# A graph and expert layer: third-part sums accumulated in PSUM through an identity matmul, fourth-part products made by GpSimd

## What was changed

For each tile of part 2, TensorE first multiplies the sums so far with the identity into the two banks, and the tile's matmuls accumulate on them; ScalarE copies the banks back, as it does for part 1, in place of VectorE's two adds. `DUE_AT` spreads the 75 sums more evenly over the chunks. In the last pipeline VectorE still makes the one-hots of part 3, and from the third tile on GpSimd multiplies them with the nine factors, in an unrolled loop with the inverse roots that it already made; the loop of the roots is unrolled with it.

```diff
--- before.py
+++ after.py
@@ -48,7 +48,7 @@
 PIECES = 4
 LATE = 12
 SUMS = [(p, t) for t in range(NT) for p in (0, 1)] + [(2, t) for t in range(NT)]
-DUE_AT = dict(zip(range(LATE, CHUNKS + 1), (0, 6, 12, 18, 24, 30, 36, 43, 50, 54, 58, 62, 66, 70, 75)))
+DUE_AT = dict(zip(range(LATE, CHUNKS + 1), (0, 5, 11, 16, 22, 27, 33, 38, 44, 49, 55, 60, 65, 70, 75)))
 SL_RING = 4
 BASE_MAX = (NT - 1) * L
 MREC = 2 * D
@@ -326,6 +326,14 @@
...
@@ -285,7 +285,7 @@
         names = """turns ld_idx ld_dsti set_v ld_w1 ld_bn2 ld_w0 ld_w ld_late dup_set zfill zfill2 zeros_set msets consts tbl_out v
             xn_ready xn_read xt_sb pr_ps tab_v tab_sb  x_up pt_ps pt_sb
             oh_ready rank_done rank_read base_ready base_set rel_v rel_ready near_ps abs_v pick_v gx_ps gx_read flds_v flds_a place_v rank_v pos_ready sum_in sum_ps spill_set
-            sl_oh sl_ohs sl_ps sl_cp sl_add x_b oh_w ohs_ready agg_ps agg_sb
+            sl_oh sl_ohs sl_ps sl_cp x_b oh_w ohs_ready agg_ps agg_sb
             nx_ready up_ps left_sb up_sb red_sb n1_ps n1_read ln_m ln_e ln_r ln_v sil_in tanh_out sil_out th_ps th_sb y_ps y_read
             xf_ready tx_ps tx_sb h_ps h_sb hr_ps hr_sb g4_ps g4_sb g_ps g_read
             ex_in ex_out rt_v rk_ps rows_out prob_rdy prob_out vals_rdy hot_rdy list_ps ids_rdy moe_rdy
@@ -326,6 +326,14 @@
                     for lag, run, over in quarter:
                         if 0 <= n - lag < NT + over:
                             run(n - lag, (n - lag) % 2)
+
+        def hot_of(dst_, small, numbers, slots, rows):
+
+            first_ = (small[0:rows, :, :], slots[0:rows, :, R_LOC:R_LOC + 1].broadcast_to([rows, TB, W]),
+                      numbers[0:rows, :].unsqueeze(1).broadcast_to([rows, TB, W]), ALU.is_equal)
+            second = (dst_[0:rows, :, :, :], small[0:rows, :, :].unsqueeze(2).broadcast_to([rows, TB, PLANES, W]),
+                      slots[0:rows, :, R_FAC:R_FAC + PLANES].unsqueeze(3).broadcast_to([rows, TB, PLANES, W]), ALU.mult)
+            return first_, second
 
         def due(c):
             return range(DUE_AT[c], DUE_AT[c + 1]) if c >= LATE else ()
@@ -534,7 +542,24 @@
                     spill_gather(c)
                 roots(2 * NT)
 
-            choose(gp, lambda: roots(NT + 2), general)
+            def nines(t, par):
+                _, nine = hot_of(ohs[par], oh6[par], iota_w, ring[t % RING], L)
+                gp.wait_ge(ld_ring[t % RING], 16 * (t // RING) + 16)
+                gp.wait_ge(s["oh_w"], t + 1)
+                gp.wait_ge(s["agg_ps"], 2 * (t - 1))
+                gp.tensor_tensor(*nine).then_inc(s["ohs_ready"], 1)
+
+            def root(i, par):
+                gp.wait_ge(s["ln_m"], 2 * i + 2)
+                gp.tensor_scalar(v2[:, :], mv2[:, :, 1], LN_EPS, None, ALU.add).then_inc(s["ln_e"], 1)
+                gp.wait_ge(s["ln_e"], i + 1)
+                gp.tensor_tensor(r2[:, :], v2[:, :], minus_half[:, :], ALU.pow).then_inc(s["ln_r"], 1)
+
+            def products(t, par):
+                if t >= 2:
+                    nines(t, par)
+
+            choose(gp, lambda: stages((((-1, products, 0), (3, root, 2)),)), general)
 
             gp.wait_ge(s["rows_out"], 16 * NT)
             for par in range(2):
@@ -634,7 +659,7 @@
             def copy_sums(n):
 
                 part, t = SUMS[n]
-                if part == 1:
+                if part:
                     act.wait_ge(s["sl_ps"], n + 1)
                     for k in range(2):
                         done = act.activation(agg[:, 4 * t + 2 * k:4 * t + 2 * k + 2, :, :].rearrange("p q s w -> p (q s w)"),
@@ -891,17 +916,18 @@
                 if part == 0 and t:
                     pe.wait_ge(s["sl_cp"], t)
                 if part == 2:
-                    if t:
-                        pe.wait_ge(s["sl_add"], 2 * t)
-                    else:
-                        pe.wait_ge(s["sl_cp"], NT)
+                    pe.wait_ge(s["sl_cp"], NT + t)
+                    for k in range(2):
+                        nc.tensor.matmul(ps[3 + k][:, 0:2 * BW], ident[:, :],
+                                         agg[:, 4 * t + 2 * k:4 * t + 2 * k + 2, :, :].rearrange("p q s w -> p (q s w)"),
+                                         start=True, stop=False, skip_group_check=True)
                 for q in range(4):
                     for h in range(2):
                         b = q + 4 * h
                         done = nc.tensor.matmul(ps[3 + q // 2][h * P:(h + 1) * P, q % 2 * BW:(q % 2 + 1) * BW],
                                                 sl_ring[n % SL_RING][0:CAPS[part], b, 0:P],
                                                 sl_ohs[n % 2][0:CAPS[part], b, :, :].rearrange("p k w -> p (k w)"),
-                                                start=(part == 2 or part == 0 and q % 2 == 0), stop=True, skip_group_check=True)
+                                                start=(part == 0 and q % 2 == 0), stop=True, skip_group_check=True)
                 done.then_inc(s["sl_ps"], 1)
 
             for c in range(AHEAD):
@@ -1350,14 +1376,6 @@
                     dve.tensor_tensor(rec[par][:, k * STEP:(k + 1) * STEP, 0:P], ps[5 + k][:, :].rearrange("p (t c) -> p t c", c=P),
                                       rb[par][:, k, :, 0:P], ALU.mult).then_inc(s["gx_read"], 1)
 
-            def hot_of(dst_, small, numbers, slots, rows):
-
-                first_ = (small[0:rows, :, :], slots[0:rows, :, R_LOC:R_LOC + 1].broadcast_to([rows, TB, W]),
-                          numbers[0:rows, :].unsqueeze(1).broadcast_to([rows, TB, W]), ALU.is_equal)
-                second = (dst_[0:rows, :, :, :], small[0:rows, :, :].unsqueeze(2).broadcast_to([rows, TB, PLANES, W]),
-                          slots[0:rows, :, R_FAC:R_FAC + PLANES].unsqueeze(3).broadcast_to([rows, TB, PLANES, W]), ALU.mult)
-                return first_, second
-
             def slot_hot(n):
                 one, nine = hot_of(sl_ohs[n % 2], sl_oh6[n % 2], iota_ps, sl_ring[n % SL_RING], CAPS[SUMS[n][0]])
                 if n >= 2:
@@ -1368,16 +1386,6 @@
                 if n >= 2:
                     dve.wait_ge(s["sl_ps"], n - 1)
                 dve.tensor_tensor(*nine).then_inc(s["sl_ohs"], 1)
-
-            def slot_add(n):
-
-                part, t = SUMS[n]
-                if part == 2:
-                    dve.wait_ge(s["sl_ps"], n + 1)
-                    dve.wait_ge(s["sl_cp"], t + 1)
-                    for k in range(2):
-                        row = agg[:, 4 * t + 2 * k:4 * t + 2 * k + 2, :, :].rearrange("p q s w -> p (q s w)")
-                        dve.tensor_tensor(row, row, ps[3 + k][:, 0:2 * BW], ALU.add).then_inc(s["sl_add"], 1)
 
 
             def add_x(t):
@@ -1447,9 +1455,6 @@
                 rows_of(c)
                 for n in due(c):
                     slot_hot(n)
-                    if n:
-                        slot_add(n - 1)
-            slot_add(len(SUMS) - 1)
 
             dve.wait_ge(s["place_v"], CHUNKS)
 
@@ -1480,6 +1485,7 @@
 
             dve.wait_ge(s["ld_w"], 16 * 15)
             dve.wait_ge(s["x_b"], NT)
+            dve.wait_ge(s["sl_cp"], 2 * NT)
             dve.wait_ge(s["sum_ps"], 1)
             dve.tensor_scalar(spill[:, :], ps[7][0:1, 0:1], 0.0, None, ALU.is_gt).then_inc(s["spill_set"], 1)
             slots_landed(dve, PARTS - 1)
@@ -1514,15 +1520,15 @@
                     dve.tensor_tensor(front[:, :, t + 1], front[:, :, t], ohx[:, :, t], ALU.add).then_inc(rt, 1)
 
             def hot(t, par):
+
                 one, nine = hot_of(ohs[par], oh6[par], iota_w, ring[t % RING], L)
                 if t >= 2:
                     dve.wait_ge(s["ohs_ready"], t - 1)
                 dve.wait_ge(ld_ring[t % RING], 16 * (t // RING) + 16)
                 dve.tensor_tensor(*one).then_inc(s["oh_w"], 1)
-                dve.wait_ge(s["oh_w"], t + 1)
-                if t >= 2:
-                    dve.wait_ge(s["agg_ps"], 2 * (t - 1))
-                dve.tensor_tensor(*nine).then_inc(s["ohs_ready"], 1)
+                if t < 2:
+                    dve.wait_ge(s["oh_w"], t + 1)
+                    dve.tensor_tensor(*nine).then_inc(s["ohs_ready"], 1)
 
             def add_last(k):
```

## The program it belongs to

```python
_x = x @ W_down + b_down
l0_pair = _x[j] * rbf_r * factor_r                       # 53125 edges, 64 columns
agg0 = jax.ops.segment_sum(l0_pair, i, num_segments=N)   # 3125 nodes
agg1 = jax.ops.segment_sum(l0_pair[:, None, :] * sph_v1, i, num_segments=N)   # 3 planes
aggh = jax.ops.segment_sum(l0_pair[:, None, :] * sph_v0, i, num_segments=N)   # 5 planes
node = jnp.concatenate([l0_node, l1_node, lh_node], axis=-1)   # from _x, agg0, agg1, aggh
h = jax.nn.silu(_layernorm(node @ W_n1 + b_n1, ln_g, ln_b))
x = x + (h @ W_n2 + b_n2 + _layernorm(x))
# then, by node: H = gelu(layernorm(x) @ W1 + b1), the best of 8 experts, its Wd, added to x
```

## Where the time went without the edit

| What | Value |
|---|---|
| median of three runs | 1067.23 us |
| profiled execution | 1064.7 us |
| its span | 1063.0 us |
| busy: PE / DVE / ACT / POOL | 72% / 68% / 31% / 47% |
| chain that ended last | PE 58%, DVE 19%, issue 9%, POOL 8% |
| L901 matmuls of the sums, parts 0 to 2 | 108.4 us busy, x912 |
| L1370 DVE products for them | 77.3 us busy, x57, 1356 ns each |
| L1380 DVE adds of part 2, 330 to 690 us | 20.4 us busy, x50, 449 ns each |
| L1525 DVE products of part 3, 330 to 690 us | 16.3 us busy, x12, 1358 ns each |

### One profiled run, no edit

How to read it: one execution, slowest core, us unless ns; L and a number is a source line. 1 busy time by engine, 2 the same in 40 slices (tenths; PEclk the granted TensorE clock), 3 DMA queues, 4 the chain that set the end, 5 groups by cost and what they waited for, 6 DMA issues and landing times.

```text
span 1063.0 us, 19960 instructions
## 1 busy us (share of the span) xinstructions
PE 768.9 (72%) x6902; PEld 633.0 (60%) x6903; DVE 719.8 (68%) x1857; ACT 332.2 (31%) x772; POOL 494.6 (47%) x542
## 2 busy tenths in 40 slices
PE   3565673333577777676766379999999997399995
PEld 2453542222465666565545247888888886388884
DVE  5879759857688888888887577777877753422221
ACT  2123232122223322222210024555555545022221
POOL 0377677777777777767777101010101010144442
PEclk9995566555667666756565589999999999599998
DMA  8689367556644544443432311232322293345552
GB/s 262 185 204 258 104 156 202 156 146 178 170 118 108 139 131 119 130 117 103 133 91 76 106 38 58 73 110 73 96 87 95 74 359 152 100 149 174 172 175 70
DMA packets 113240, 144.74 MB, mean 136 GB/s; under 512 B 48383, under 2 KB 82613, under 8 KB 113015
## 3 DMA queue, kind: packets, MB, share of 16 engines
q1 hardware_dynamic: 72839, 80.92, 29.0%
q0 software_dynamic: 18880, 38.01, 11.5%
q10 hardware_dynamic: 21424, 24.56, 7.0%
HBM read 79.51 MB, written 64.53 MB: 136 GB/s over the span
## 4 chain that ended last, share of the span: by engine, by line
PE 58%; DVE 19%; issue 9%; POOL 8%; DMA 3%; ACT 2%; ACTq 0%; DVEq 0%; POOLq 0%; SPq 0%
PE bank L901 12%; PE bank L1138 10%; PE bank L1020 9%; POOL sorted_edges L516 7%; DVE arena L1310 4%; PE bank L984 3%; PE bank L993 3%; PE bank L962 3%; DVE work L1321 3%; PE bank L881 3%; PE bank L858 2%; PE bank L1128 2%; PE bank L1013 2%; PE bank L1044 2%; DVE work L1326 2%
## 5 line engine op out<-in xcount | busy, mean ns | idle before, releaser
L516 POOL DMA_INDIRECT sorted_edges<-work x416 | 405.2, 974 | 182.0 <-issue 126.9
L901 PE MATMUL bank<-recs,w_sb 80*64 80x144 f32 (+2 forms) x912 | 108.4, 413 | 62.6 <-DVE arena L1380 27.2
L901 PEld LDWEIGHTS bank<-recs,w_sb 80*64 80x64 f32 (+2 forms) x912 | 90.8, 203 | 77.4 <-issue 77.4
L528 POOL TENSOR_SCALAR v<-mv 128x2 f32<-128x2 f32 x27 | 10.5, 388 | 261.1 <-DVE mv L1580 223.6
L1138 PE MATMUL bank<-arena 128*128 x464 | 106.6, 384 | 0.0
L612 ACT ACTIVATE arena<-bank,from_p 128x1024 bf16<-128x1024 f32 x52 | 57.7, 1110 | 139.2 <-PE bank L831 122.4
L1020 PE MATMUL bank<-work,w_sb 128*128 128x128 f32 x800 | 99.3, 277 | 0.0
L1310 DVE TENSOR_SCALAR arena<-keys,arena 128x101 bf16<-128x101 bf16 x416 | 99.1, 330 | 0.1
L1020 PEld LDWEIGHTS bank<-work,w_sb 128*128 128x128 f32 x800 | 95.1, 192 | 1.2
L1138 PEld LDWEIGHTS bank<-arena 128*128 128x128 f32 x464 | 87.0, 192 | 11.6 <-issue 0.5
L858 PE MATMUL bank<-arena,uppb 128*128 128x101 bf16 x416 | 40.5, 265 | 72.7 <-DVE work L1321 72.7
(11 more groups left out here) (222 smaller groups left out, 1406.6 us busy)
## 6 DMA issues: line engine op xcount, KB each, us to landing
arena<-in_edge_rows SPq DMA_DIRECT2D x26, 584.0 KB, 4.6
sorted_edges<-work SPq DMA_DIRECT2D x8, 1850.0 KB
node_rows<-arena ACTq DMA_DIRECT2D x25, 512.0 KB, 4.7
arena<-in_L_ffn_Wd SPq DMA_DIRECT2D x8, 1024.0 KB, 14.4
arena<-sorted_edges SPq DMA_DIRECT2D x25, 296.0 KB, 4.2
sorted_edges<-work POOLq DMA_INDIRECT x416
w_sb<-sorted_edges SPq DMA_DIRECT2D x19, 296.0 KB
sorted_edges<-work SPq DMA_DIRECT2D x3, 1665.0 KB
```

What stands on the lines that cost most here:

```text
L516: gp.indirect_dma_start(out=srt[:, :], out_offset=bass.IndirectOffsetOnAxis(ap=posi[:, c * CHUNK + t:c * CHUNK + t + 1], axis=0), in_=rec[ ...
L901: done = nc.tensor.matmul(ps[3 + q // 2][h * P:(h + 1) * P, q % 2 * BW:(q % 2 + 1) * BW], sl_ring[n % SL_RING][0:CAPS[part], b, 0:P], sl_o ...
```

## On the chip

The edit cost 0.72% of the run time.

| | median us | lowest to highest | runs |
|---|---|---|---|
| before | 1068.13 | 1059.99 to 1076.72 | 20 |
| after | 1077.74 | 1066.73 to 1087.2 | 20 |

The ratio is 1.0072 with a 95% interval of 1.0045 to 1.01: 1068.13 x 0.0072 = 7.7 us slower, 4.8 to 10.7. All ratios here are worked out from the single fast runs (one run of after, 1087.2 us, counts as slow and is left out), so a ratio need not be the quotient of two medians, which here lie 9.6 us apart. The profiled execution took 1080.84 us, its span is 1079.1 us.

What follows compares the result with a forecast made beforehand. The third part's sums on TensorE at half clock were taken to decide: 5.0 us each against 3.19, times 25, +46 us. Less 12 for chunk heads, 5 for clock and 3 for the fourth part: +26 us, 1093 us, range 1062 to 1115.

Steps and rivals of the forecast that it cites:

- That TensorE would pay for the identity matmuls and the copy's gap, one after the other: Third part's sums: two identity matmuls ahead (1.95 us at half clock), ScalarE's copy gap behind (0.88 us), around 2.20 us.
- That nearly all sums of the third part would run at half clock, with 5 us off for a higher one: Third part: 5.0 us a sum against 3.19, times 25, +46 us; 5 us off for a clock lifted part of the time.
- strongest way to the other side: Third part: matmuls bring the full clock, 3.3 us a sum, shorter chunk heads, 1052 us; faster by over 0.5% given 0.13.
- That the new table of when the sums are due merely moves work: First two parts: spreading the first 50 sums over nine chunks instead of eight merely moves work; no term in the sum.
- That the way from one chunk's sums to the next would be 2 us shorter, because the wait for the add shrinks: Chunk heads: the wait for the add, up to 3.7 us, shrinks about 2 us in each of six chunks, -12 us.
- That the fourth part gives 3 us: Fourth part's pipeline: VectorE's products are off the path; moving them to GpSimd gives perhaps 3 us while the pipeline fills.

## Looking back

### Why the forecast had the right side and three times the size

The prediction said slower, 1093 us, and the kernel took 1077.74 us, inside its range. Where it said +26 us, the measured change is +7.7 us.

- **That TensorE would pay for the identity matmuls and the copy's gap, one after the other: right in kind.** The gap between sums was taken as 0.88 us and is 0.90 us. The two identity matmuls were put at 0.98 us at the full clock and 1.95 us at half clock, and took 1.21 and 2.26 us; a sum at half clock was put at 5.0 us, and 5.28 us was measured.
- **That nearly all sums of the third part would run at half clock, with 5 us off for a higher one: this step failed.** It priced the 25 sums at 5.0 us each instead of 3.19, +46 us in all. In the kernel after, only the first one or two steps from sum to sum of a chunk take 3.9 to 5.3 us, and the rest take 3.24 us; the mean within a chunk is 3.95 us, and 20 such steps cost 20 x (3.95 - 3.19) = 15 us where the forecast had 46 - 5 = 41. The granted clock in those chunks was 0.80, against 0.58 before: TensorE, which before paused 1.00 us after every 2.19 us of matmuls, now paused 0.90 us after 4.4 us of them, and went to the full clock after one or two such bursts. That the matmuls did this, and not VectorE being ahead, is shown by the kernel before with the two matmuls alone put ahead of each sum, their result thrown away and the adds left on VectorE: the clock of two chunks went from 0.58 and 0.50 to 0.93 and 0.86, and the kernel took +1.23% (0.8% to 1.67%), or 13 us, where two such matmuls at half clock for all 25 sums would have cost 25 x 1.95 = 49 us (an estimate). At the full clock the sum's own matmuls take 1.20 us instead of 2.19, which pays for most of the 1.21 us in front of them. The Trainium skill, TensorE: Matmul & The Clock Gate, section What's actually happening, describes the throttled state as the default that activity releases, between 1.2 and 2.4 GHz; by that rule the added work lifts the clock, and the traces of the third part agree (identity matmuls of 2.26 us early in a chunk and 1.21 us later in it). But bursts of that length did not lift it everywhere. These are sums of the first two parts in the kernel after (start us, us, what, idle before), all at half clock:

```profile
348.44 4.11 PE L927 MATMUL bank<-recs,w_sb 80*64 80x144 f32 x32 [0.66 <-issue]
353.44 2.19 PE L927 MATMUL bank<-recs,w_sb 80*64 80x144 f32 x16 [0.89 <-ACT arena L665]
355.38 2.16 PE L927 MATMUL bank<-recs 112*64 112x144 f32 x16
358.44 4.11 PE L927 MATMUL bank<-recs,w_sb 80*64 80x144 f32 x32 [0.89 <-ACT arena L665]
```

  The forecast took sums like these as its reason to expect half clock. Why the third part's bursts of 4.4 us reach the full clock, and these of 4.1 us did not, stays open. The prediction named the full clock as its strongest way to the other side, with 3.3 us a sum, and took only 5 us off for a part of it in its sum. It holds for 12 of the 20 steps.
- **That the new table of when the sums are due merely moves work: it holds alone, and not together with the accumulation.** Accumulation stands for the identity matmuls and ScalarE's copy in place of VectorE's add. The new table gives the third part's 25 sums five chunks instead of six, and the first two parts' 49 of 50 sums nine instead of eight. Alone it measured a ratio of 1.0004 (0.997 to 1.0039). Together with the accumulation it made 1.0109 (1.0075 to 1.0142), where the accumulation alone made 1.0034 (1.0004 to 1.0064); and the whole change with the old table put back is only 1.0025 (0.9992 to 1.0059). The pair thus costs 0.7% more than its two halves, by my estimate from the three intervals give or take 0.6%, just clear of noise. The traces do not show why. From the first to the last of the third part's sums the accumulation adds 7.1 and 10.5 us in two kernels with the old table, 11.5 and 9.5 us in two with the new one, and the delays of the two alone at the start of chunk 25 (568.7 and 566.1 against 560.4 us, together 574.4) add up to nearly the 575.6 us of both. So the cause of the pair's extra cost is open, and part of it may be chance.
- **That the way from one chunk's sums to the next would be 2 us shorter, because the wait for the add shrinks: the size half right, the wait wrong.** From the start of a chunk's last sum to the start of the next chunk's first it is 10.5 us in the mean (9.2 to 11.2) against 12.0 (11.4 to 12.5), over four such ways with sums of the third part instead of five: 6 us in place of the forecast 12. TensorE's idle time ahead of the first sum is no shorter, 3.0 us against 2.8 in the mean. It no longer waits for an add but for VectorE's first products, which come only after its other rows of the chunk; in the code the identity matmuls stand behind this wait, though they don't need the products. To start them earlier was not tried.
- **That the fourth part gives 3 us: the size fits, but no run shows it clear of noise.** GpSimd's products took 2158 ns each against VectorE's 1358 ns, off the path. With only these products moved, the ratio is 0.9982 (0.9954 to 1.0011), -1.9 us. The whole change at 1.0072 against 1.0109 without the move says -4 us, with overlapping intervals. The Trainium skill, GPSIMD Engine Reference, section Performance versus the Vector engine, gives 1.96 times VectorE's time for an elementwise add of two fp32 inputs; here, for a product, it is 2158 / 1358 = 1.6 times.

The main cause of the measured loss: the sums of the third part make TensorE run two more fp32 matmuls and wait for ScalarE's copy, at 3.95 us from sum to sum instead of 3.19, nearly all of the difference in the one or two steps at the head of each chunk that still run wholly or partly at half clock. That makes 15 us by the trace, of which the shorter ways between chunks give back 6 and the fourth part 2 to 4: about +6 us, an estimate from one trace of each kernel, where 7.7 was measured. In runs, this accumulation alone costs 0.34% and with the new table 1.09% (medians 1078.85 against 1066.9 us); what the table adds to it is measured and not explained.

### What to carry to other kernels

A matmul added to a stretch in which TensorE pauses after each burst must be priced at both clocks: here it bought back most of its own time from the matmuls around it, and cost most at the start of each chunk's sums. Adding sums in PSUM in place of an add on VectorE takes the add out of TensorE's wait, but puts a copy there; here it left the gap at 0.90 us where it had been 1.00 us, since the copy of a bank (408 ns) is nearly as long as the add (449 ns). And a table that evens out a schedule should be tried apart from the change that it was made for: with the old table the same change measured 1.0025 instead of 1.0072.

### What had not been expected of the hardware

In the kernel with only the accumulation, two chunks ran at the full clock throughout, 20.5 and 20.7 us, while the next took 23.4 us at 0.85: the same code, with clocks that differ from chunk to chunk. And the runs of one kernel spread widely, 1066.73 to 1087.2 us after and 1059.99 to 1076.72 us before, while two profiled executions 16.1 us apart stand for medians 9.6 us apart. The mean granted clock of a run goes with its time: in the kernel after 0.823 in the fastest of its 20 runs and 0.784 in the slowest (correlation -0.86), and in 29 runs of the kernel before the correlation is -0.79. In which chunks the clock differs from run to run was not traced, and what decides it was not tried.
